# Local attention's projections from a shifted and split x, v's early in the step, and the turns of x moved in the gated layers

### What is the reference?

```python
def _layer(x, wqkv, qs, ksc, wo, lg, lb, w1, b1, w2, b2):     # two times
    h = shift_token(x)             # features 64..127 from the token before
    q, k, v = jnp.split(h @ wqkv, 3, axis=-1)                 # 8 heads of 64
    q = l2norm(q) * qs
    k = l2norm(k) * ksc
    q, k = rotary_xpos(q, k)
    o = local_attention(q, k, v)   # windows of 64, each with the one before
    x = x + o @ wo
    h = shift_token(x)
    h = (h - mu) / jnp.sqrt(var + 1e-05) * lg + lb
    a, g = jnp.split(h @ w1 + b1, 2, axis=-1)
    return x + (a * gelu(g)) @ w2 + b2
```

### Which lines change?

The transposed x is no longer kept as float32 and shifted tile by tile. Whoever turns x (the norm ahead of the gated layers, and the gated part of the first layer) writes it shifted already, as a rounded high part (ScalarE) and the rest (VectorE), and wqkv is split in the same way at the start of each local attention. Each projection is three products of such parts, added up in PSUM. v's projection comes right after q's and k's, and its copy ahead of theirs. The loop is written out, and the projections, norms and turns of tiles past the end are left out. In the gated part the turn of x for the next layer comes one batch later, behind the up products, and the last layer has none.

```diff
+def shift_high(nc, keep, src, b, done):
+    high = keep["xs_high"]
+    nc.scalar.activation(high[0:64, b, 0:S], src[0:64, :], ACT.Copy)
+    nc.scalar.activation(high[64:P, b, 1:S + 1], src[64:P, :], ACT.Copy).then_inc(done, 1)
+
+def shift_low(nc, keep, src, b, done):
+    high, low = keep["xs_high"], keep["xs_low"]
+    nc.vector.tensor_tensor(low[0:64, b, 0:S], src[0:64, :], high[0:64, b, 0:S], ALU.subtract)
+    nc.vector.tensor_tensor(low[64:P, b, 1:S + 1], src[64:P, :], high[64:P, b, 1:S + 1], ALU.subtract
+                            ).then_inc(done, 1)
...
 class Norm:
...
         for b in range(NB):
             if b + 1 < NB:
                 moments(b + 1)
             normalise(b)
+            if self.shifted and b:
+                low(b - 1)
+        if self.shifted:
+            low(NB - 1)
...
 def local_attention(nc, ctx, io, keep, layer):
...
-        for t in range(TPB):
-            step(t, t)
-        with eng.Fori(1, NB) as b:
-            for t in range(TPB):
-                step(TPB * b + t, t)
+        for n in range(NT):
+            step(n, n % TPB)
...
+        for w in range(3):                                            # ScalarE
+            nc.scalar.activation(w_high[:, w, :], wqkv[:, w, :], ACT.Copy).then_inc(w_h, 1)
...
             copy_pT(n, t, 1)
-            copy_qk(n + 2)
+            if n + 2 < NT:
+                copy_v(n + 2, (t + 2) % TPB)
+                copy_qk(n + 2)
...
-            copy_v(n + 2, (t + 2) % TPB)
...
-        def shifted(n, t):                                            # VectorE
...
+        for w in range(3):
+            dve.wait_ge(w_h, w + 1)
+            nc.vector.tensor_tensor(w_low[:, w, :], wqkv[:, w, :], w_high[:, w, :], ALU.subtract).then_inc(w_l, 1)
...
         def step(n, t):
-            shifted(n + 2, (t + 2) % TPB)
             rowmax(n, t, 0)
...
+        def project(bank, n, t, w):                                   # TensorE
+            c = slice(t * P, (t + 1) * P)
+            pe.wait_ge(w_l, w + 1)
+            for i, (a, b) in enumerate(((xs_high, w_high), (xs_high, w_low), (xs_low, w_high))):
+                ins = nc.tensor.matmul(bank, a[:, n // TPB, c], b[:, w, :], start=(i == 0), stop=(i == 2))
+            return ins
...
             for w in range(2):
-                ins = nc.tensor.matmul(ps[:, w, :], hT[:, :], wqkv[:, w, :], start=True, stop=True)
+                ins = project(ps[:, w, :], n, t, w)
...
-            wait_past(pe, y_add, n - 2)
+            wait_past(pe, y_add, n - 3)
             wait_past(pe, v_ev, n)
-            nc.tensor.matmul(m_ps, hT[:, :], wqkv[:, 2, :], start=True, stop=True).then_inc(v_mm, 1)
+            project(m_ps, n, t, 2).then_inc(v_mm, 1)
...
         def spread(n):
             pe.wait_ge(r_wide, n + 1)
-            pe.wait_ge(v_ev, n + 3)
+            pe.wait_ge(v_ev, min(n + 4, NT))
+            wait_past(pe, y_add, n)
...
-            project_qk(n + 2)
+            if n + 2 < NT:
+                project_qk(n + 2, (t + 2) % TPB)
+                project_v(n + 2, (t + 2) % TPB)
...
                 output(n - 1)
-            project_v(n + 2)
...
 def gated_mlp(nc, ctx, io, keep, layer):
+    onward = layer + 1 < LAYERS
...
             if b + 1 < NB:                                            # ScalarE
                 copy_hn(b + 1)
-            act.wait_ge(x2_mm, b + 1)
-            nc.scalar.activation(xT[:, b, :], ps[:, 7, :], ACT.Copy).then_inc(x2_ev, 1)
+            if onward and b:
+                copy_x2(b - 1)
+        if onward:
+            copy_x2(NB - 1)
...
+            if onward and b:                                          # VectorE
+                low_x2(b - 1)
             dve.wait_ge(y_mm, b + 1)
...
             if b:                                                     # TensorE, down(b)
-                pe.wait_ge(x2_ev, b)
+                pe.wait_ge(y_add, b)
+                if onward:
+                    pe.wait_ge(x2_low, b)
...
             up(b)
+            if onward and b:
+                turn_x2(b - 1)
             if b + 1 < NB:
                 turn_hn(b + 1)
             down(b)
-            pe.wait_ge(y_add, b + 1)
-            turn(7, lambda t: x[:, b * TPB + t, :], x2_mm)
+        if onward:
+            turn_x2(NB - 1)
```

More of the change, by code:

```diff
@@ L112, in __init__ @@
                 load(self.m_w2[i][0:r, k, :], io["l_w2"][i, k * P:k * P + r, :])
+def shift_high(nc, keep, src, b, done):
[7 more added lines that the diff above has]
+                            ).then_inc(done, 1)
 class Norm:
-    def __init__(self, nc, ctx, keep, ps, banks, ready, counts, prefix):
+    def __init__(self, nc, ctx, keep, ps, banks, ready, counts, prefix, shifted=False):
         def sb(name, shape):
@@ L126, in __init__ @@
         self.nc, self.keep, self.ps, self.banks, self.ready, self.counts = nc, keep, ps, banks, ready, counts
+        self.shifted = shifted
         self.stats = sb("stats", [P, NT, 6])
@@ L140, in __init__ @@
         self.turn_ev = sem("turn_ev")
+        self.low_done = sem("low_done")
+        self.pad_set = sem("pad_set")
     def pool(self, pool):
@@ L173, in normalise, with low @@
             ins.then_inc(self.norm_done, 1)
+        def low(b):
+            dve.wait_ge(self.turn_ev, b + 1)
+            shift_low(nc, self.keep, self.ps[:, self.banks[b], :], b, self.low_done)
+        if self.shifted:
+            for tile in (self.keep["xs_high"], self.keep["xs_low"]):
+                nc.vector.memset(tile[64:P, :, 0:1].bitcast(F32), 0.0).then_inc(self.pad_set, 1)
         moments(0)
@@ L191, in scalar @@
             act.wait_ge(self.turn_mm, b + 1)
-            self.nc.scalar.activation(self.keep["xT"][:, b, :], self.ps[:, self.banks[b], :],
-                                      ACT.Copy).then_inc(self.turn_ev, 1)
+            if self.shifted:
+                shift_high(self.nc, self.keep, self.ps[:, self.banks[b], :], b, self.turn_ev)
+            else:
+                self.nc.scalar.activation(self.keep["xT"][:, b, :], self.ps[:, self.banks[b], :],
+                                          ACT.Copy).then_inc(self.turn_ev, 1)
 def wait_past(eng, sem, count):
@@ L1223, in attention1 @@
     SCALE = HD1 ** -0.5
-    norm = Norm(nc, ctx, keep, ps, [0, 1, 2, 3], x_add, [QUADS * (b + 1) for b in range(NB)], "cn_")
+    norm = Norm(nc, ctx, keep, ps, [0, 1, 2, 3], x_add, [QUADS * (b + 1) for b in range(NB)], "cn_", shifted=True)
     block = ctx.enter_context(nc.Block())
@@ L1613, in local_attention @@
     base_c, base_s, wmask, identb = pre.base_c, pre.base_s, pre.wmask, pre.identb
-    hT = sb("hT", [P, P])
     qk_raw = sb("qk_raw", [P, 2, INNER])
@@ L1637, in local_attention @@
     oT = sb("oT", [P, INNER])
-    x, ident = keep["x"], keep["ident"]
+    w_high = sb("w_high", [P, 3, INNER], F32R)
+    w_low = sb("w_low", [P, 3, INNER], F32R)
+    x, xs_high, xs_low, ident = keep["x"], keep["xs_high"], keep["xs_low"], keep["ident"]
     inited = sem("inited")
     tab_done = sem("tab_done")
-    hT_done = sem("hT_done")
+    w_h = sem("w_h")
+    w_l = sem("w_l")
     qk_mm = sem("qk_mm")
@@ L1678, in each_tile @@
     def each_tile(eng, step):
-        for t in range(TPB):
-            step(t, t)
-        with eng.Fori(1, NB) as b:
-            for t in range(TPB):
-                step(TPB * b + t, t)
-    def first(n):
-        return isinstance(n, int) and n == 0
+        for n in range(NT):
+            step(n, n % TPB)
     @block.gpsimd
@@ L1693, in _ @@
         nc.gpsimd.memset(prob[:, :, :, :], 0.0).then_inc(inited, 1)
-        nc.gpsimd.memset(keep["xT_pad"], 0.0).then_inc(inited, 1)
         nc.gpsimd.memset(ones[:, :], 1.0).then_inc(inited, 1)
-        pool.wait_ge(inited, 4)
+        pool.wait_ge(inited, 3)
         h = HD2 // 2
@@ L1737, in step @@
         def step(n, t):
-            norms(n + 1, (t + 1) % TPB)
+            if n + 1 < NT:
+                norms(n + 1, (t + 1) % TPB)
             widen(n)
-            rope_s(n + 2, (t + 2) % TPB)
+            if n + 2 < NT:
+                rope_s(n + 2, (t + 2) % TPB)
         each_tile(pool, step)
@@ L1745, in _ @@
     def _(act):
-        act.wait_ge(inited, 4)
+        act.wait_ge(inited, 3)
         def copy_qk(n):
@@ L1812, in step @@
             exps(n, t, 1)
-            if not first(n):
+            if n:
                 copy_o(n - 1)
             copy_pT(n, t, 1)
-            copy_qk(n + 2)
+            if n + 2 < NT:
+                copy_v(n + 2, (t + 2) % TPB)
+                copy_qk(n + 2)
             exps(n, t, 2)
             exps(n, t, 3)
-            copy_qT(n + 1, (t + 1) % TPB)
+            if n + 1 < NT:
+                copy_qT(n + 1, (t + 1) % TPB)
             copy_pT(n, t, 3)
-            copy_kT(n + 1, (t + 1) % TPB)
-            squares(n + 2)
-            copy_v(n + 2, (t + 2) % TPB)
+            if n + 1 < NT:
+                copy_kT(n + 1, (t + 1) % TPB)
+            if n + 2 < NT:
+                squares(n + 2)
         each_tile(act, step)
```

(76 more changed lines are left out.)

### Where does the old version spend its time?

The page is one execution under the profiler, slowest core; times in us unless marked ns, Lnnn a source line. Parts: engine busy times, 40 slices in busy tenths (PEclk is TensorE's granted clock), DMA queues, the critical chain, the costliest instruction groups (busy, mean ns, idle before and its releaser), DMA issues. The chain is left out here.

```text
span 1763.0 us, 31454 instructions
## 1 busy us (share of the span) xinstructions
PE 1552.0 (88%) x10342; PEld 1047.8 (59%) x10342; DVE 1198.2 (68%) x2294; ACT 1087.0 (62%) x2368; POOL 532.5 (30%) x490
## 2 busy tenths in 40 slices
PE   6999999999799999999788888859888787898875
PEld 4777777777678888888433222325555554565543
DVE  2676667667577777777567666648788546887844
ACT  2555555555578888888356666637777535777641
POOL 1223223222402222221100000046666505666631
PEclk9999999999899999999769898979999998999988
DMA  6000000000022212221000000000000000000000
GB/s 222 1 2 0 0 0 0 0 0 1 1 87 72 72 71 71 71 69 38 1 1 1 1 1 1 1 1 1 2 1 0 0 1 1 1 1 0 0 0 24
DMA packets 18959, 36.12 MB, mean 20 GB/s; under 512 B 5748, under 2 KB 10992, under 8 KB 16688
## 3 DMA queue, kind: packets, MB, share of 16 engines
q1 hardware_dynamic: 18880, 35.09, 5.8%
HBM read 33.91 MB, written 1.18 MB: 20 GB/s over the span
## 5 line engine op out<-in xcount | busy, mean ns | idle before, releaser
L957 DVE TENSOR_TENSOR m_hidp<-m_hid,m_hidp 128x512 fp32r<-128x512 f32 x256 | 179.2, 726 | 76.9 <-ACT m_hidp L879 75.9
L378 ACT ACTIVATE a_prob<-ps,a_negmax 128x512 f32<-128x512 f32 (+3 forms) x256 | 133.8, 525 | 143.8 <-DVE a_negmax L448 143.8
L884 ACT ACTIVATE m_hid<-ps,pre_w 128x512 f32<-128x512 f32 x256 | 175.2, 685 | 61.8 <-PE ps L1093 61.3
L1148 PE MATMUL ps<-m_hidp,m_w2p 128*128 128x512 f32 x768 | 190.6, 397 | 0.0
L1093 PE MATMUL ps<-m_xp,m_w1p 128*128 128x512 f32 x768 | 190.0, 397 | 0.0
L1320 ACT ACTIVATE c_sb_pT<-ps 128x1024 f32<-128x1024 f32 x128 | 130.4, 1024 | 89.8 <-PE ps L1501 88.5
L1378 DVE TENSOR_REDUCE c_sb_negmax<-ps 128x2 f32<-128x1024 f32 x128 | 153.9, 1220 | 40.4 <-PE ps L1485 40.3
L334 POOL TENSOR_TENSOR a_qk_r<-a_qk_c,a_qk_s 128x512 f32<-128x512 f32 x64 | 81.3, 1270 | 330.2 <-DVE a_qk_s L439 330.2
L1785 ACT ACTIVATE l_sb_prob<-ps,l_sb_negmax,l_sb_rn 128x192 f32<-128x192 f32 (+1 forms) x256 | 123.9, 494 | 91.6 <-DVE l_sb_negmax L1882 91.6
L1093 PEld LDWEIGHTS ps<-m_xp,m_w1p 128*128 128x128 f32 x768 | 145.7, 190 | 36.6 <-issue 3.0
L1148 PEld LDWEIGHTS ps<-m_hidp,m_w2p 128*128 128x128 f32 x768 | 144.3, 188 | 34.8 <-issue 0.3
(11 more groups left out here) (229 smaller groups left out, 3285.2 us busy)
## 6 DMA issues: line engine op xcount, KB each, us to landing
m_gate_all<-m_gates_d SPq DMA_DIRECT2D x16, 1024.0 KB, 4.6
pre_w<-w1T SPq DMA_DIRECT2D x14, 258.0 KB, 2.7
pre_w<-w2T SPq DMA_DIRECT2D x14, 256.0 KB, 2.8
pre_wqkv<-wqkv SPq DMA_DIRECT2D x2, 768.0 KB
keep_xT<-xT SPq DMA_DIRECT2D x1, 1024.0 KB, 6.1
keep_x<-x SPq DMA_DIRECT2D x1, 1024.0 KB, 5.9
out<-keep_x SPq DMA_DIRECT2D x4, 256.0 KB, 2.3
pre_m_w<-l_w SPq DMA_DIRECT2D x2, 341.0 KB
```

Of the source, the lines that this page charges most:

```text
L378: nc.scalar.activation(prob[:, u % 4, 0:width(p)], score_ps(b, p, j)[:, 0:width(p)], ACT.Exp, bias=negmax[:, u:u + 1], accum_out=den[:, b ...
L884: nc.scalar.activation(hid[:, c % 2, f, :], ps[:, f, :], ACT.Gelu, bias=w1[:, k, FF + f:FF + f + 1]).then_inc(gelu_done, 1)
L957: nc.vector.tensor_tensor(hidp[:, c % 2, 1, f, :], hid[:, c % 2, f, :], hidp[:, c % 2, 0, f, :], ALU.subtract).then_inc(low_done, 1)
L1148: ins = nc.tensor.matmul(ps[:, 4 + c % 2, :], w2p[:, k, a, f, :], hidp[:, c % 2, b, f, :], start=(f == 0 and i == 0), stop=(f == FB - 1 an ...
```

### What were the times without the change?

| | before |
|---|---|
| median of 3 runs | 1775.78 us |
| profiled execution, its own time | 1764.99 us |
| its span | 1763.0 us |
| TensorE busy | 1552.0 us (88%) |
| VectorE busy | 1198.2 us (68%) |
| ScalarE busy | 1087.0 us (62%) |
| GpSimd busy | 532.5 us (30%) |

### Faster or slower?

New time over old: 0.9858, so faster.

| | before | after |
|---|---|---|
| median | 1772.07 us (4 runs, 1767.27 to 1777.44) | 1746.27 us (4 runs, 1745.05 to 1750.49) |
| profiled execution, its own time | 1764.99 us | 1745.05 us |
| span | 1763.0 us | 1743.3 us |

The ratio is 0.9858, with a 95% interval of 0.9819 to 0.9897: 25.8 us less by the medians. The two profiled executions differ by 19.7 us. The work ahead of the change (latent attention, experts, most of the small attention) is the same in all kernels of this study, and yet took 1155.5 to 1170.2 us in their profiled executions; so a cause is read from the lengths of the stretches behind it, which agree far better than the whole times.

The account below looks back on a forecast made before the run. The prediction took each local attention step to be bound by a chain through the row maximum, with TensorE busiest but not full. Its sum was 1775.8 - 22 (steps) - 3 (past the end) + 5 (splitting) = 1756 us, range 1738 to 1769.

Parts of the forecast that it names:

- the two local attentions: Local attention, 32 steps in two layers: 22 us less in the steps, about 3 us more from projections past the end.
- the tails: End of each local attention: about 3 us saved in all because the two projections past the end are gone.
- VectorE's copies: Local attention step: both shift copies go, the second taking 1.21 us directly ahead of the first row maximum.
- The price of three parts: Projections in a step: a product of three rounded parts costs about 0.74 us, nine parts in a row about 2.2 us.
- 1.10 us for a float32 product: Projections before the change: one float32 product of two records taken as 1.10 us, the price three parts were set against.
- TensorE's work: Local attention: TensorE's work shrinks by about 1 us per step through the cheaper projections.
- the prediction's first argument: Local attention step: next scores start right behind the output product, without v's projection between; row maximum some 1.7 us earlier.
- The 13.27 us: Local attention: length of one step before the change, from one addition of y to the next, applied to 32 steps.
- The 0.7 us gained per step: Local attention: each step 0.7 us shorter, after part of the earlier row maximum goes back to v's moved projection.
- The prediction's 1784 us: Counter-case: nine parts ahead of the first turn and the first gated layer's new wait eat the gain; slower by over 0.5%: 0.06.
- The first gated layer: Gated part of layer 0: loses about 6 us, as down products wait for the two-part copy and subtraction behind the normalised copy.
- The second gated layer: Gated part of layer 1: gains about 6 us, as a 0.79 us wait and half of 1.10 us of turns leave TensorE's path.

### Why was the prediction right in sum and wrong in its parts?

The forecast was 1756 us, 20 us less than before, from 1738 to 1769; the kernel took 1746.27, 25.8 us less than 1772.07. Direction and size held. The lengths of the changed stretches in the two profiled executions hold 20.1 us of the gain; the other 5.7 are not placed, and lie within the spread of the whole times (1767 to 1777 and 1745 to 1750). The parts did not come out as forecast: the two local attentions gave 34.5 us where 25 were expected, and the gated layers and the norm took back 14.4 us where 5 were expected. That the two misses nearly cancel is luck.

**The main cause.** The kernel became faster because its two local attentions fell from 460.1 to 425.5 us. The largest part was one that the forecast priced at almost nothing: with only the loop written out and the work past its end left out, the kernel before gave 16.6 of these 34.5 us, and 15.5 of the 20.1 us net over all stretches. The other parts gave 10.4 and 9.4 us, in the order in which the runs put them on, and v's new place, put on last, took 1.8 us back outside the steps; but the norm and the gated layers took 13.3 us more than in the kernel with the loop alone.

- The loop written out, with the work past the end left out: 16.6 us (443.5 us for the two stretches). Of these 9.9 us lie in the last two steps and the tail of the two layers, and 6.6 us in the steps before, 0.33 us each in four steps. The prediction gave 3 us to the tails and nothing to the loop.
- The shift in place of VectorE's copies: 10.4 us (433.1 us for the two stretches, when the loop is written out and the copies are gone, but the products are float32 and v's projection stands at the end of the step). The prediction counted on them, but for the wrong length: without the copies the row maximum came 0.83 us earlier behind the addition of y (the output product's sum into x, which ends a step), but the first turn of the probabilities only 0.03 us, since it waits for the projections; in four steps 1.44 us was left, 0.36 us per step. The same copies, put back into the changed kernel without their wait for v's projection, cost 0.36 us in four steps. That it was their place behind that projection that cost time is the likely reading; there, the cheaper products had also left VectorE idle ahead of the maximum.
- Three rounded parts in place of one float32 product: 9.4 us (423.7 us, v's projection still at the end of the step), net of splitting the weights. The price of three parts was right (0.74 us, seen as 2.21 us for nine). The price that it was set against was not: 1.10 us for a float32 product came from adding up records that overlap, and by the starts it was 0.89 to 0.95 us, so TensorE's work shrank by 0.5 to 0.6 us per step and not by 1. But the prediction let it shrink "TensorE's work" only, and these products stand on the chain: with float32 products in the changed kernel the first turn came 0.47 us later and the step was 0.47 us longer.

v's place was the prediction's first argument, and is worth nothing: with v's projection back at the end of the step the kernel took 1744.54 us against 1746.27, and four steps 48.15 us against 47.94. The argument was that without the copies and v's projection the scores start early, the row maximum comes 1.7 us earlier, part of that goes back to the nine parts, and what is left moves the whole step up. The scores did start earlier (0.53 us behind the addition of y against 1.33) and the maximum came 1.50 us earlier. What failed is the premise that the step hangs on that maximum. The first turn behind it came only 0.48 us earlier, and it waits for the products: with v's projection at the end the scores came 0.63 us later again, and neither the first turn nor the step did. The step became 0.87 us shorter all the same. In this kind of step 0.34 us of that came from the written-out loop, 0.15 from the missing copies and 0.46 from the three parts, and v's place took 0.08 back.

The 13.27 us that the forecast took for every step is the longest kind; four in a row, a batch of tiles, average 13.05. The 0.7 us gained per step is near the 0.74 us that four steps show without the loop's share, but it is made of other terms. The prediction's 1784 us for the case in which only the splitting is left doesn't follow from its own terms either (1775.8 + 5 is 1781).

By the timeline of one step after, a step is one closed chain: scores, values, products, first turn, VectorE's sum of the rotated halves, GpSimd's normalised k, the third row maximum's product, exponentials, turns, key copy, next scores. TensorE works on it both before the scores and before the first turn, so moving v's 0.74 us from one to the other leaves the sum as it was, as the two runs with v's projection at the end show, with parts and with float32 products (0.21 us and 0.11 us in four steps, with opposite signs).

**What took it back.** The first gated layer was expected to lose about 6 us and lost 13.6. The cause named was right (the down products wait for the two-part copy and the subtraction behind the normalised copy), and the wait was mis-sized in two ways. It came in three batches, 3.47, 3.47 and 2.80 us. And behind it TensorE ran the down products at a granted clock of 0.63, 0.53 and 0.70, in 4.54, 5.32 and 4.04 us in place of 2.94, which is 5.1 us more. With ScalarE's copy moved ahead of the normalised one the first two waits were 1.40 us and the layer 66.15 us, 6.3 less. The second gated layer gave 4.7 us where 6 were expected. The norm cost 5.5 us; 5 were expected for it and the weights, and the split of the weights shows no cost ahead of the first tile (26.5 and 26.1 us with it, 26.8 and 26.3 without, to the first reciprocals of the two layers).

With x shifted in place and float32 products, the whole took 1747.15 us, no different from the change: the split pays 14.4 us in the local attentions, some 4 of them in single steps at a lower granted clock, and costs 12.9 in the norm and the first gated layer.

What stays open: the shares of the parts belong to this order of adding them and to one profiled execution each, so they hold to some 2 us; why a step in the loop is longer; what the copies alone cost in the kernel before; and why their removal shortens steps of the first tiles of a batch more (12.11 to 11.45 us) than the others (12.93 to 12.78).

### What carries over to other kernels?

Before a gain is expected from moving an operation within a loop, follow the loop once round: if the engine is on the closed chain at the old place and at the new one, only the operation's own length counts. Count what a loop does past its end, and price it by the tail it leaves behind: here it was 5 us per layer. A wait put on TensorE can be paid again where its clock falls behind the wait (5.1 us here, on top of waits of 9.7 us); place what frees a bank first in the queue of the engine that does it. Price an instruction by the starts of it and its follower, since records of products overlap. And compare variants by the stretches that differ: here whole times within 0.7% of each other hid local attentions that differ by 20 us.

### What did the runs show of the hardware?

A small VectorE product can be held until GpSimd's is done. The maximum's product of 128x2 took 0.16 us at the median; in the step after it took 0.58 us and ended at 1319.37, where GpSimd's product, begun at 1318.32, ended at 1319.36. It is on the chain: the exponential starts at 1319.41. In the changed kernel with the copies put back, a copy of 64x128 took 1.24 us beside GpSimd's rotation; at the start of the first local attention of the kernel before, the same size took 0.22 us with GpSimd idle:

```profile
1170.73 0.22 DVE L1837 COPY l_sb_hT<-keep_xT 64x128 f32<-64x128 f32 x1
```

The Trainium skill, page "SBUF — State Buffer", section "SBUF: two separate sides", has one port pair shared by these two engines, locked for a whole instruction; the ends of the maximum's product and of GpSimd's agree.

A float32 product of 128x512 shows as two records, and three of them before a turn take 2.68 us (0.89 each); nine rounded parts take 2.21 us. The Trainium skill, page "FP8 and Floating Point Precision", section "TensorE Precision Notes", gives true float32 four passes through the array. By that, three single passes would be an estimated 0.75 of it; here three parts are 0.82 of one product.

The granted clock fell to 1.2 GHz for part of the down products behind a wait in three of four batches (0.63, 0.53 and 0.70 on the mean), and stayed at 2.4 GHz in the first, which had no wait directly ahead of it. With waits of 1.40 us it stayed up in one batch (1.00) and fell in the next (0.63), behind the same wait; so the last wait alone did not decide it. It fell in single steps of local attention too: 13.40 us at 0.87 in place of 12.05 at 1.00. The Trainium skill, page "TensorE: Matmul & The Clock Gate", section "What's actually happening", has the slow clock as the default, released by activity; that fits the falls behind the waits of 2.80 to 3.47 us.
